# The 17-tap convolution of a graph block computed in two phases (even and odd nodes), with products on half the columns

**Profiler page.** How to read it: one execution, slowest core, us unless ns; L and a number is a source line. 1 busy time by engine, 2 the same in 40 slices (tenths; PEclk the granted TensorE clock), 3 DMA queues, 4 the chain that set the end, 5 groups by cost and what they waited for, 6 DMA issues and landing times.

```text
span 1082.7 us, 17973 instructions
## 1 busy us (share of the span) xinstructions
PE 975.1 (90%) x5118; PEld 777.0 (72%) x5118; DVE 718.7 (66%) x2502; ACT 365.8 (34%) x691; POOL 587.7 (54%) x639
## 2 busy tenths in 40 slices
PE   3999999999999999999999999999999999518881
PEld 3777777777777777777777777777787777416661
DVE  5256666666677777777777777677777776638860
ACT  3233333333333333333333333333333333103330
POOL 4435444455544565665555565565656654425775
PEclk9899999999999999999999999999999999756665
DMA  4003011000011111111111111111111110053320
GB/s 133 20 21 70 30 30 31 29 29 30 21 40 41 51 50 50 50 49 47 33 39 39 47 47 47 47 49 49 49 49 49 39 31 26 27 131 83 85 79 0
DMA packets 79511, 50.53 MB, mean 47 GB/s; under 512 B 15572, under 2 KB 75160, under 8 KB 79331
## 3 DMA queue, kind: packets, MB, share of 16 engines
q1 hardware_dynamic: 60434, 30.54, 10.5%
q0 software_dynamic: 9408, 17.16, 5.0%
q10 hardware_dynamic: 9618, 2.22, 1.1%
HBM read 30.60 MB, written 21.37 MB: 48 GB/s over the span
## 4 chain that ended last, share of the span: by engine, by line
PE 76%; DVE 5%; issue 5%; ACT 5%; SPq 3%; DMA 3%; POOL 1%; ACTq 0%; DVEq 0%; POOLq 0%
PE psum L1029 19%; PE psum L1030 17%; PE psum L1031 17%; PE psum L1039 5%; PE psum L1207 3%; PE psum L1214 3%; PE psum L1121 3%; PE psum L1132 2%; PE psum L1069 2%; PE psum L1058 2%; ACT dist_l L666 2%; ACT dist_r L664 2%; DMA rows_in<-sorted_rows 2%; DVE dist_l L924 1%; SPq L389 1%
## 5 line engine op out<-in xcount | busy, mean ns | idle before, releaser
L1029 PE MATMUL psum<-h_hi,wt_hi 128*128 128x512 f32 x544 | 229.4, 422 | 0.0
L1030 PE MATMUL psum<-h_lo,wt_hi 128*128 128x512 f32 x544 | 216.8, 399 | 0.0
L1031 PE MATMUL psum<-h_hi,wt_lo 128*128 128x512 f32 x544 | 216.6, 398 | 0.0
L508 POOL DMA_INDIRECT out<-t_out,ids x160 | 159.4, 996 | 72.1 <-issue 46.0
L498 POOL DMA_INDIRECT sorted_rows<-row,slot x128 | 131.3, 1026 | 63.3 <-issue 33.2
L1029 PEld LDWEIGHTS psum<-h_hi,wt_hi 128*128 128x128 f32 x544 | 103.0, 189 | 26.6 <-issue 4.2
L1031 PEld LDWEIGHTS psum<-h_hi,wt_lo 128*128 128x128 f32 x544 | 102.6, 189 | 26.2
L1030 PEld LDWEIGHTS psum<-h_lo,wt_hi 128*128 128x128 f32 x544 | 103.1, 189 | 19.7
L541 POOL TENSOR_TENSOR h_lo<-h,h_hi 128x512 fp32r<-128x512 f32 x32 | 41.4, 1293 | 139.2 <-DVE h_hi L922 139.2
L546 POOL TENSOR_TENSOR work<-xnT,work 128x512 f32<-128x512 f32 x32 | 41.2, 1288 | 107.5 <-ACT work L679 107.5
L601 ACT ACTIVATE t_ynT<-psum 128x512 f32<-128x512 f32 x40 | 23.9, 598 | 168.7 <-PE psum L1039 168.7
(11 more groups left out here) (170 smaller groups left out, 2138.0 us busy)
## 6 DMA issues: line engine op xcount, KB each, us to landing
rows_in<-sorted_rows SPq DMA_DIRECT2D x160, 66.0 KB, 1.9
x_nat<-in_x SPq DMA_DIRECT2D x32, 256.0 KB, 3.3
adj_nat<-in_adj SPq DMA_DIRECT2D x32, 256.0 KB, 3.0
out<-t_out,ids POOLq DMA_INDIRECT x160
sorted_rows<-row,slot POOLq DMA_INDIRECT x128, 2.3
sorted_rows<-fill_row ACTq DMA_DIRECT2D x17, 66.0 KB, 1.6
work<-in_L_gnn_conv_w SPq DMA_DIRECT2D x1, 1088.0 KB
sorted_rows<-fill_row SPq DMA_DIRECT2D x16, 66.0 KB
```

Source lines behind the costliest of these rows:

```text
L508: pool.indirect_dma_start(out=out_rows[:, :], out_offset=bass.IndirectOffsetOnAxis(ap=ids[:, n.par, t:t + 1].bitcast(u32), axis=0), in_=t_ ...
L1029: pe.matmul(dst, wh, hi, start=start, stop=False)
L1030: pe.matmul(dst, wh, lo, start=False, stop=False)
L1031: return pe.matmul(dst, wl, hi, start=False, stop=stop)
```

**Timings so far.**

- median of 3 runs: 1086.05 us
- the profiled execution, its time: 1084.97 us
- the profiled execution, its span: 1082.7 us
- TensorE matmul (PE) busy: 975.1 us, 90% of the span
- VectorE (DVE) busy: 718.7 us, 66%
- GpSimd (POOL) busy: 587.7 us, 54%
- ScalarE (ACT) busy: 365.8 us, 34%
- share of TensorE in the chain that ended last: 76%
- matmuls of the long convolution: 1632, 662.8 us of summed durations (they overlap)

**Reference program.**

```python
xc = jnp.transpose(x, (0, 2, 1))
h = relu(bn1(conv1d(xc, conv1_w, pad=0)))        # 1 tap, 128 -> 128
h = bn2(conv1d(h, conv2_w, pad=8))               # 17 taps along the nodes, 128 -> 128
x_conv = transpose(relu(h + xc))
s = x @ w_se.T + b_se                            # 3 numbers a node
A = jnp.exp(-dist(s, s)) * adj
msg = relu(x @ w_msg.T + b_msg)
x_nmp = einsum('bnm,bmd->bnd', A, msg)
# GRU gates r, z, n from [x_conv, x_nmp] and x; x = x + GRU
# then each token goes through one of 32 small experts, chosen by an argmax of router logits
```

**Patch.** The nodes of a quad are laid out by parity. With `o` the odd nodes, `e` the even ones and `e'` the even ones moved by one, three products are formed, each on 256 columns: the sums of two neighbouring taps (8, and the last tap alone) on `o`, the 9 even taps on `e - o`, the 8 odd taps on `e' - o`. The first is part of both phases; each of the two others is added to one phase. That is 26 blocks of three matmuls with 256 columns, in place of 17 blocks of three with 512.

- Weights: the sums of taps are formed once and turned and split as the others are; ten groups of weights are prepared in place of eight.
- ScalarE writes `h1` with padding, and makes the high parts (of `o` right after the squares of the distances, of the differences after the two gate tanh). VectorE forms the two differences. GpSimd makes the low parts in two operations.
- PSUM: the shared product has half of bank 0, the two others have bank 7, which held the message product of two graphs and its router columns; they wait until VectorE has read those (`msg_sum`, `routed_ok`). The GRU product `W_HH + 2`, which also uses bank 7, is moved behind the read of the convolution.
- VectorE adds the shared product to `xnT`, copied to both phases, and later adds bank 7 to that.
- The message product of `front` stands ahead of the distances, GpSimd normalises `front` before it scatters the rows of an older quad, and `LATE_BUFS` is 6.

```diff
-BANKS = (5, 6, 7, 4, 2, 3, 0, 1)
+BANKS = (5, 6, 9, 4, 2, 3, 0, 1, 7, 8)
...
 # GpSimd
+                if front.exists() and q.exists():
+                    wait_quad(pool, xnT_done, front + (-2))
+                    rstd_and_normalize(front)
                 if old.exists():
...
                     scatter_rows(old)
-                if front.exists() and q.exists():
-                    wait_quad(pool, xnT_done, front + (-2))
-                    rstd_and_normalize(front)
...
-                    wait_quad(pool, h1_hi_ok, front)
-                    pool.tensor_tensor(h1_lo[:, p, :, PAD:PAD + NODES], by_graph(h1[:, p, :]),
-                                       f(h1_hi[:, p, :, PAD:PAD + NODES]), ALU.subtract).then_inc(h1_lo_ok, 1)
+                    wait_quad(pool, odd_hi_ok, front)
+                    pool.tensor_tensor(h1_lo[:, p, ODD, :, PAD // 2:PAD // 2 + HALF],
+                                       odd_nodes(h1[:, p, :, PAD:PAD + NODES]),
+                                       f(h1_hi[:, p, ODD, :, PAD // 2:PAD // 2 + HALF]), ALU.subtract
+                                       ).then_inc(odd_lo_ok, 1)
+                    wait_quad(pool, less_hi_ok, front)
+                    pool.tensor_tensor(h1_lo[:, p, 0:2, :, :], h1_less[:], f(h1_hi[:, p, 0:2, :, :]), ALU.subtract
+                                       ).then_inc(less_lo_ok, 1)
 # ScalarE
...
+                    wait_quad(act, conv2_done, front + (-2))
+                    wait_quad(act, h1_full, front)
+                    act.activation(h1_hi[:, p, ODD, :, PAD // 2:PAD // 2 + HALF],
+                                   odd_nodes(h1[:, p, :, PAD:PAD + NODES]), ACT.Copy).then_inc(odd_hi_ok, 1)
...
+                if front.exists():
+                    wait_quad(act, less_ok, front)
+                    act.activation(h1_hi[:, p, 0:2, :, :], h1_less[:], ACT.Copy).then_inc(less_hi_ok, 1)
 # VectorE
...
+                if q.exists():
+                    wait_quad(dve, shared_done, q)
+                    dve.scalar_tensor_tensor(
+                        out=in_pairs(work[:, T_, :]),
+                        in0=bank[0][:, 0:TOK // 2].rearrange("p (m o) -> p m o", o=1).to_broadcast([128, TOK // 2, 2]),
+                        scalar=vec[:, V_T2:V_T2 + 1], in1=in_pairs(xnT[:, q.par, :]), op0=ALU.add, op1=ALU.add
+                        ).then_inc(shared_ok, 1)
...
                     wait_quad(dve, conv2_done, q)
-                    dve.scalar_tensor_tensor(out=work[:, T_, :], in0=bank[0], scalar=vec[:, V_T2:V_T2 + 1],
-                                             in1=xnT[:, q.par, :], op0=ALU.add, op1=ALU.add).then_inc(xc_t, 1)
+                    wait_quad(dve, shared_ok, q)
+                    halves = in_pairs(work[:, T_, :]).rearrange("p m s -> p s m")
+                    dve.tensor_tensor(halves, bank[7].rearrange("p (s m) -> p s m", s=2), halves, ALU.add
+                                      ).then_inc(xc_t, 1)
...
                     wait_quad(dve, h1_full, front)
-                    wait_quad(dve, conv2_done, front + (-2))
-                    dve.tensor_copy(h1_hi[:, p, :, PAD:PAD + NODES], by_graph(h1[:, p, :])).then_inc(h1_hi_ok, 1)
+                    wait_quad(dve, less_lo_ok, front + (-1))
+                    odd = odd_nodes(h1[:, p, :, 0:PADDED])
+                    dve.tensor_tensor(h1_less[:, EVEN_LESS, :, :], even_nodes(h1[:, p, :, 0:PADDED]), odd, ALU.subtract)
+                    dve.tensor_tensor(h1_less[:, NEXT_LESS, :, :], even_nodes(h1[:, p, :, 2:PADDED + 2]), odd,
+                                      ALU.subtract).then_inc(less_ok, 1)
 # TensorE
+            half_taps = ([(ODD, W_SUM + i if i < SUMS else W_CONV2 + TAPS - 1, i) for i in range(SUMS + 1)]
+                         + [(EVEN_LESS, W_CONV2 + 2 * i, i) for i in range(SUMS + 1)]
+                         + [(NEXT_LESS, W_CONV2 + 2 * i + 1, i) for i in range(SUMS)])
+            half_dst = {ODD: bank[0][:, 0:TOK // 2], EVEN_LESS: bank[7][:, 0:TOK // 2],
+                        NEXT_LESS: bank[7][:, TOK // 2:TOK]}
             def conv2(q, taps):
                 for k in taps:
-                    last = block_of(W_CONV2 + k, bank[0], h1_hi[:, q.par, :, k:k + NODES],
-                                    h1_lo[:, q.par, :, k:k + NODES], k == 0, k == TAPS - 1)
+                    part, weights, i = half_taps[k]
+                    if part == EVEN_LESS and i == 0:
+                        wait_quad(pe, less_hi_ok, q)
+                        wait_quad(pe, less_lo_ok, q)
+                        wait_quad(pe, msg_sum, q)
+                        wait_quad(pe, routed_ok, q)
+                    last = block_of(weights, half_dst[part], h1_hi[:, q.par, part, :, i:i + HALF],
+                                    h1_lo[:, q.par, part, :, i:i + HALF], i == 0,
+                                    i == (SUMS - 1 if part == NEXT_LESS else SUMS))
+                    if part == ODD and i == SUMS:
+                        last.then_inc(shared_done, 1)
...
-                    conv2(q, range(0, 6))
+                    conv2(q, range(0, 12))
...
-                    conv2(q, range(6, 8))
+                    conv2(q, range(12, 15))
...
-                    conv2(q, range(8, 11))
+                    conv2(q, range(15, 19))
...
-                    conv2(q, range(11, 15))
+                    conv2(q, range(19, 25))
...
-                    conv2(q, range(15, TAPS)).then_inc(conv2_done, 1)
+                    conv2(q, range(25, len(half_taps))).then_inc(conv2_done, 1)
...
                     block_of(W_IH_NMP + 2, bank[6], nh, nl, True, False)
+                    wait_quad(pe, xc_t, q)
+                    block_of(W_HH + 2, bank[7], xh, xl, True, True).then_inc(gate_n_h, 1)
...
+                    wait_quad(pe, se_sq, front)
+                    if q.exists():
+                        wait_quad(pe, gh_ok, q)
+                    for g in range(QG):
+                        last = pe.matmul(msg_ps[g // 2][:, g % 2, :], xnT[:, p, g * 128:g * 128 + 128],
+                                         wmsg[:], start=True, stop=True)
+                    last.then_inc(msg_done, 1)
                     wait_quad(pe, h1_full, front)
-                    wait_quad(pe, se_sq, front)
                     wait_quad(pe, se_l, front)
...
                     last.then_inc(dist_done, 1)
-                    if q.exists():
-                        wait_quad(pe, gh_ok, q)
-                    for g in range(QG):
-                        last = pe.matmul(msg_ps[g // 2][:, g % 2, :], xnT[:, p, g * 128:g * 128 + 128],
-                                         wmsg[:], start=True, stop=True)
-                    last.then_inc(msg_done, 1)
```

More of the change, by code:

```diff
@@ L40 @@
 SURE = 2
-LATE_BUFS = 8
+LATE_BUFS = 6
 LOOPS = ((4, 7), (14, 29))
 BN_VECTORS, BIASES, SMALL_ONES = 8, 6, 5
-BANKS = (5, 6, 7, 4, 2, 3, 0, 1)
+BANKS = (5, 6, 9, 4, 2, 3, 0, 1, 7, 8)
+WEIGHT_BANK = (0, 1, 2, 3, 4, 5, 6, 5, 6, 7)
 W_CONV2, W_CONV1 = 0, TAPS
@@ L53 @@
 W_MSG = W_HH + 3
-W_SMALL = W_MSG + 1
+W_SUM = W_MSG + 1
+SUMS = TAPS // 2
+W_SMALL = W_SUM + SUMS
 SE_COL = W_SMALL * 128
@@ L57 @@
 WT_COLS = SE_COL + SE_ROWS
+ODD, EVEN_LESS, NEXT_LESS = 2, 0, 1
+HALF = NODES // 2
+HALF_PADDED = PADDED // 2
 class Step:
@@ L188, in program @@
         adjT = sb("adjT", [128, 2, TOK])
-        h1 = sb("h1", [128, 2, TOK])
-        h1_hi = sb("h1_hi", [128, 2, QG, PADDED], f32r)
-        h1_lo = sb("h1_lo", [128, 2, QG, PADDED], f32r)
+        h1 = sb("h1", [128, 2, QG, PADDED + 2])
+        h1_less = sb("h1_less", [128, 2, QG, HALF_PADDED])
+        h1_hi = sb("h1_hi", [128, 2, 3, QG, HALF_PADDED], f32r)
+        h1_lo = sb("h1_lo", [128, 2, 3, QG, HALF_PADDED], f32r)
         dist_l = sb("dist_l", [SE_ROWS, 2, TOK])
@@ L256, in program @@
         fill_row = sb("fill_row", [128, ROW])[:, :]
+        c2_sums = rows_in[:, :, :, :].rearrange("p a t c -> p (a t c)")[:, 0:128 * SUMS]
         ints = sb("ints", [128, EXPERTS * TG], i32)
@@ L272, in program @@
         (ln1_stats, ln1_mv, ln1_nv, ln1_rstd, xn_ready, x_kept, xnT_done, xnT_full, xnT_hi_ok, xnT_lo_ok,
-         adjT_done, adjT_ok, conv1_done, h1_full, h1_hi_ok, h1_lo_ok, se_done, se_sq, se_l, msg_done, msg_sum,
-         msg_ok, dist_done, exp_ok, att_ok, nmp_done, nmp_hi_ok, nmp_lo_ok, conv2_done, xc_t, xc_hi_ok,
+         adjT_done, adjT_ok, conv1_done, h1_full, less_ok, odd_hi_ok, odd_lo_ok, less_hi_ok, less_lo_ok, se_done, se_sq, se_l, msg_done, msg_sum,
+         msg_ok, dist_done, exp_ok, att_ok, nmp_done, nmp_hi_ok, nmp_lo_ok, shared_done, shared_ok, conv2_done, xc_t, xc_hi_ok,
          xc_lo_ok, gate_n_h, gate_r, gate_z, gate_n_i, gh_ok, tr_ok, tz_ok, rgh_ok, w_ok, n_ok, gru_d,
@@ L279, in program @@
             sem(n) for n in """ln1_stats ln1_mv ln1_nv ln1_rstd xn_ready x_kept xnT_done xnT_full
-            xnT_hi_ok xnT_lo_ok adjT_done adjT_ok conv1_done h1_full h1_hi_ok h1_lo_ok se_done se_sq
```

(76 more changed lines are left out.)

**Predicted.** TensorE was taken to bound the steps: 2.2 + 0.4 - 1.3 = 1.3 us gained a step, 42 us in 32 steps, against about 3 us more at the start. Forecast 1048 us, range 1026 to 1072 us.

**Effect.** The kernel now needs 2.0% more time.

The changed kernel takes 1109.6 us, the median of 5 runs (1096.73 to 1111.86), against 1085.8 us for the kernel before in the same series: ratio 1.0205, 95% interval 1.0175 to 1.0234. It is slower by 24 us where 38 us less was forecast.

A forecast was written before the change was run, and what follows sets the result against it.

The forecast's parts named there:

- TensorE bounds the steps, so saved matmul time moves the end: Whole step: TensorE, with 76% of the chain and only 0.6 us idle, sets the time unless a new wait eats the saving.
- A 256-column matmul costs 0.125 us: Convolution: 78 half-width matmuls cost 9.8 us in place of 12.0 us for 51 of 512 columns, 2.2 us saved a step.
- The slower outcome that was named: Convolution: unhidden weight loads of 0.19 us make 78 matmuls cost 14.8 us, about 1165 us in all; chance of slower 0.09.
- The message product first gives 0.4 us: End of step on TensorE: the message product ahead of the distances fills their 0.6 us wait, counted as 0.4 us.
- TensorE stands 1.0 to 1.5 us for bank 7: Second convolution product: TensorE waits for VectorE's reads of message product and router columns, taken as 1.3 us a step.
- The forecast of 1.3 us gained a step: Net of each step: 2.2 saved plus 0.4 from the message product less 1.3 of waiting, 42 us in 32 steps.
- The rest fits into idle time: Steps: the remaining added work, about 1.3 us on VectorE and 0.8 us on GpSimd, fits into their idle time.
- two more weight groups cost 3 us: Start of the kernel: preparing two more groups of weights costs about 3 us.
- the tail is unchanged: Tail: its buffers stay enough for the picks made two ahead; no time was given.

**Why the prediction was wrong.**

**Main cause.** The second product of the new convolution goes into PSUM bank 7, which VectorE frees too late: TensorE stands 2.2 us in 30 of 32 steps (66.2 us in the profile), and these stops make the chip grant half the clock for short stretches (92.2 us at 0.5 between 30 and 930 us, 6.9 before). With the stops filled by matmuls that nothing reads, the same kernel takes 1060.54 us in place of 1109.6, so the half clock costs 49 us (37 us between the two profiled executions, as that of the changed kernel was the fastest of five). With VectorE's slot arithmetic moved behind the reads of the bank it takes 1029.07 us: another 31 us for the standing itself, although a new wait of about 1.15 us a step came up in that run. Without the half clock the change is a gain of 25 us on 1085 us; with it, it is a loss of 24 us.

**"TensorE bounds the steps, so saved matmul time moves the end": right in part.** Behind the aggregation it held. Ahead of it VectorE sets the pace: with only the message product and the normalising moved up in the kernel before, the convolution began 0.5 us earlier and TensorE stood 0.52 us ahead of the aggregation; 1086.07 us, no change. The kernel before had no slack there. VectorE's message sum ended at 412.0 us, the relu on ScalarE followed, and the aggregation started 0.1 us after that:

```profile
412.06 0.63 ACT L687 ACTIVATE msg<-msg 128x512 f32<-128x512 f32 x1 [2.92 <-DVE msg L945]
```
```profile
412.79 1.13 PE L1121 MATMUL psum<-att,msg 128*128 128x128 f32 x8
```

**"A 256-column matmul costs 0.125 us": right.** They start 0.123 us apart, so 78 cost 9.6 us against 12.0 for 51 of 512 columns (0.236 us each): 2.4 us a step saved, where 2.2 were forecast. (The forecast's own 0.24 us would have made 12.2 us of 51; its 12.0 is what the trace has.) The slower outcome that was named, a weight load of 0.19 us that does not hide, did not come. The Trainium skill, "TensorE: Matmul & The Clock Gate", section "Back-to-back issue gap", lists 262 cycles for 256 columns; by that it would be an estimated 0.109 us each and 8.5 us for 78. The measurement decides: with a 128-column f32 weight load for each it is 0.123 us.

**"The message product first gives 0.4 us": wrong.** The 0.6 us wait does go, but an earlier start of the convolution is only a longer stop at the first thing that comes from VectorE. The forecast counted the gain and did not take it off again at the wait for bank 7.

**"TensorE stands 1.0 to 1.5 us for bank 7": the right wait, sized too small.** It is 2.2 us. The router read ends 5.6 us after the convolution's start, where it was 4.0 us. About 0.5 us of this is the earlier start of the convolution. Another 0.5 us fits the copy on ScalarE ahead of the gate tanh (L694, 0.45 us), for which 0.4 was forecast. The remaining 0.6 us no term had: from the start of the last GRU sum to the end of the router read VectorE takes 5.7 us (557.09 to 562.81) and took 5.1 us (407.21 to 412.29). The operations are the same; three of them are long now and two were then. VectorE in the kernel before:

```profile
407.21 0.69 DVE L933 TENSOR_TENSOR work<-psum,work 128x512 f32<-128x512 f32 x1
...
408.95 1.10 DVE L789 CAST row<-token 128x4 int32<-128x4 f32 x1
409.96 0.16 DVE L790 TENSOR_SCALAR slot<-slot_f 128x4 int32<-128x4 f32 x1
410.15 1.15 DVE L791 TENSOR_SCALAR slot<-slot 128x4 int32<-128x4 int32 x1
```

VectorE in the changed kernel, and GpSimd beside it:

```profile
557.09 0.69 DVE L992 TENSOR_TENSOR work<-psum,work 128x512 f32<-128x512 f32 x1
...
558.02 0.99 DVE L824 TENSOR_SCALAR token<-token 128x4 f32<-128x4 f32 x1
558.92 0.18 DVE L825 TENSOR_TENSOR place<-psum,place 128x32 f32<-128x32 f32 x1
559.03 1.36 DVE L826 TENSOR_TENSOR slot_e<-slot_e,onehot 128x128 f32<-128x128 f32 x1
560.42 0.29 DVE L827 TENSOR_REDUCE slot_f<-slot_e 128x4 f32<-128x128 f32 x1
560.75 0.80 DVE L830 CAST row<-token 128x4 int32<-128x4 f32 x1
...
562.46 0.35 DVE L1010 TENSOR_TENSOR routed<-psum,std 128x64 f32<-128x64 f32 x2
```
```profile
557.56 1.42 POOL L564 TENSOR_TENSOR h_lo<-h_less,h_hi 128x576 fp32r<-128x576 f32 x1 [1.13 <-ACT h_hi L707]
558.93 1.31 POOL L569 TENSOR_TENSOR work<-xnT,work 128x512 f32<-128x512 f32 x1
560.19 1.33 POOL L576 TENSOR_TENSOR att<-work,adjT 128x512 f32<-128x512 f32 x1
```

Each long one ends within 0.15 us of the end of a GpSimd operation: 559.01, 560.39 and 561.55 against 558.98, 560.24 and 561.52. The new pass L564, which makes the low parts of the differences, adds the third encounter; this is read from the rows, and no run left that pass out alone. With the slot arithmetic later, out of these passes' way, the same three take 0.16, 0.29 and 0.25 us. The Trainium skill, "SBUF — State Buffer", section "Who interferes with whom", says that VectorE and GpSimd share one port pair, and that where both need it the first holds it for its whole instruction while the other blocks; the trace agrees for these rows (0.99, 1.36 and 0.80 us).

**What the stop does to the clock: put at nothing, and the step that turned the sign.** The forecast of 1.3 us gained a step held no price for the clock after a stop. 0.8 us a step was left of that gain (28.3 us a step against 29.1, both at full clock; the terms give much the same, 2.4 saved and 0.5 by the earlier start, less 2.2 of standing), about 25 us; it was outweighed by 49 us of half clock. Full-width matmuls show it too: with a stop of 2.34 us put into the kernel before, 47.8 us at half clock appear in its steps after the first 40 us and it takes 1178.0 us; with a stop of 1.63 us none appear there, and 1134.56 us is what the stops alone cost. The Trainium skill, "TensorE: Matmul & The Clock Gate", section "Part 1: The HAM clock gate (the "warmup" mystery)", says that a monitor of the engine's recent activity sets its clock to one of two levels; these runs agree: their clock records hold 1.00 and 0.5 alone, and with the stops of 2.2 us filled the stretches at 0.5 go from the steps.

**"The rest fits into idle time; two more weight groups cost 3 us; the tail is unchanged": right in part.** No added operation of VectorE or GpSimd ends a wait of TensorE of its own, but GpSimd's new pass appears to lengthen VectorE's work ahead of the bank 7 read, as said. The 3 us at the start do not show: the first convolution began at 31.9 us in the changed kernel, at 34.6 us in the one with filled stops, and at 33.9 us before. From the last step's start to the end it is 182.1, 179.2 and 179.7 us.

**What stays open.** Why neighbouring steps with the same stop of 2.2 us hold no, a short or a long stretch at half clock was not tried, nor what stop length between 1.63 and 2.2 us begins it. Nor is it known why 2.2 us with half as wide matmuls bring more half clock (0.95 over 320 to 880 us) than 2.34 us with full-width ones (0.98). The two reorderings were tried in the kernel before and not taken out of the changed one. The five runs of the changed kernel spread from 1096.73 to 1111.86 us, with mean clocks of 0.878 to 0.898; that the half clock makes this spread is likely and not shown.

**What to carry to other kernels.**

When matmul work ahead of a wait is made shorter, take the shortening off again at that wait: the other engine here delivered no earlier for it, and TensorE only stood longer. A buffer that is reused for a new purpose brings its old reader into the path, so follow that reader's whole queue back; here moving 3 us of unrelated VectorE work behind two reads was worth 80 us. And a stop in a dense stream can have two prices, its length and, at the 2.2 us of this kernel, the clock after it. To tell them apart, fill the stop with matmuls that nothing reads.

**What the runs showed of the hardware.**

- Stops of TensorE in an otherwise dense step, clock over 320 to 880 us: 1.63 us (full width), 1.00; 2.2 us (half as wide matmuls), 0.95; 2.34 us (full width), 0.98. A stretch of 3.4 us at half clock cost its step 1.6 us.
- f32r matmuls of 256 columns with a fresh 128x128 f32 weight load each start 0.123 us apart at full clock and 0.21 us apart at half clock, 1.7 times as much and not twice.
- A VectorE operation on 4 numbers a partition took 0.99 us beside a GpSimd pass and 0.16 us away from it.
